# A new aim for the threshold search, forward sums in two parts, and an earlier copy of the spread inverses

**Trace summary.** One profiled execution on the slowest core, in us unless ns is written; L12 is line 12 of the kernel. 1 busy time (PEld: TensorE's weight loads), 2 busy tenths in 40 slices (PEclk: granted clock), 3 DMA queues, 4 the chain that ended last, 5 costly groups with the idle time before them and its releaser, 6 DMA issues. The chain is left out here.

```text
span 5823.2 us, 88724 instructions
## 1 busy us (share of the span) xinstructions
PE 3902.4 (67%) x22724; PEld 2210.2 (38%) x22724; DVE 3880.8 (67%) x16089; ACT 3159.7 (54%) x5196; POOL 1684.9 (29%) x1119
## 2 busy tenths in 40 slices
PE   6488887776537754775547667767764477577679
PEld 5344443334324432343224433433442234334434
DVE  2222223888678867886778768868886788688831
ACT  1011112787448744885448657856873487478710
POOL 0000001453224322442224234424431244244300
PEclk8788887667556765676656756765675567666789
DMA  2301011001100010001000110010001000100034
GB/s 93 123 37 44 37 44 49 21 17 33 33 11 17 24 42 15 16 21 44 18 11 17 32 35 21 21 43 21 21 21 42 16 16 21 47 21 16 25 127 137
DMA packets 135205, 210.95 MB, mean 36 GB/s; under 512 B 30265, under 2 KB 97349, under 8 KB 130117
## 3 DMA queue, kind: packets, MB, share of 16 engines
q1 hardware_dynamic: 85510, 154.09, 8.0%
q10 hardware_dynamic: 49120, 50.71, 2.5%
HBM read 151.53 MB, written 53.22 MB: 35 GB/s over the span
## 5 line engine op out<-in xcount | busy, mean ns | idle before, releaser
L882 POOL TENSOR_TENSOR near<-side,gap 128x512 f32<-128x512 fp8e4 (+14 forms) x480 | 1070.6, 2247 | 2236.0 <-DVE gap L1265 1500.8
L1044 ACT ACTIVATE junk<-gap,thr 128x512 fp8e4<-128x512 f32 (+14 forms) x960 | 1204.9, 1255 | 313.9 <-DVE thr L1164 272.4
L912 PE MATMUL at_ps_s<-at_kt,at_qt 32*128 32x512 f32 (+3 forms) x2560 | 979.1, 899 | 416.2 <-DVE gap L1132 374.6
L944 PE MATMUL at_ps_o<-pt,v_sb 128*32 128x128 f32 x8704 | 533.2, 323 | 677.2 <-ACT pt L1028 674.1
L1179 DVE MAX8 cand<-near 128x8 f32<-128x128 f32 (+20 forms) x5280 | 931.7, 252 | 79.5 <-POOL near L882 69.7
L1132 DVE TENSOR_SCALAR_CACHE_REDUCE gap<-at_ps_s 128x1024 f32<-128x1024 f32 (+7 forms) x768 | 670.5, 910 | 342.9 <-PE at_ps_s L919 184.1
L1028 ACT ACTIVATE pt<-at_ps_t 128x512 f32<-128x512 f32 x1088 | 629.0, 593 | 374.6 <-PE at_ps_t L932 374.0
L932 PE MATMUL at_ps_t<-at_id_sb,gap 128*128 128x128 f32 x4352 | 776.8, 317 | 0.0
L1044 ACT ACTIVATE side<-gap,thr 128x512 fp8e4<-128x512 f32 (+14 forms) x480 | 601.1, 1252 | 311.2 <-DVE thr L1169 289.9
L1056 ACT ACTIVATE exps<-gap 128x512 f32<-128x512 f32 (+14 forms) x480 | 529.7, 1150 | 382.1 <-DVE gap L1265 380.8
L1265 DVE SCALAR_TENSOR_TENSOR gap<-gap,cut,exps 128x512 f32<-128x512 f32 (+14 forms) x480 | 653.1, 1415 | 107.7 <-DVE flag L1228 76.0
(11 more groups left out here) (167 smaller groups left out, 3632.5 us busy)
## 6 DMA issues: line engine op xcount, KB each, us to landing
f_xt<-xt_d SPq DMA_DIRECT2D x128, 512.0 KB
qk_d<-qk SPq DMA_DIRECT2D x16, 1024.0 KB, 3.9
xin<-x SPq DMA_DIRECT2D x16, 512.0 KB, 4.0
xt_d<-xt ACTq DMA_DIRECT2D x16, 512.0 KB, 2.7
h_xt<-xt_d ACTq DMA_DIRECT2D x4, 2048.0 KB, 14.2
w_sb<-wqk SPq DMA_DIRECT2D x8, 1024.0 KB, 6.7
at_kt<-qk_d SPq DMA_DIRECT2D x8, 1024.0 KB, 6.7
at_qt<-qk_d SPq DMA_DIRECT2D x128, 64.0 KB, 2.8
```

What stands on the lines that cost most here:

```text
L882: nc.gpsimd.tensor_tensor(near[:, r % 2, 0:n], side[:, r, 0:n], gap_of(s, r, n), ALU.mult).then_inc(near_ready, 1)
L912: mm = pe.matmul(ps_s[:, ch % 2, k:k + w], qt[rows, s % 4], kt[rows, k0 + k:k0 + k + w], start=True, stop=not diagonal, skip_group_check=True)
L944: mm = pe.matmul(ps_o[HD * r:HD * (r + 1), 0:P], v_sb[:, j], pt[:, b % 2, bass.ts(r, P)], start=(j == 0), stop=(j == plan.tile[s]), skip_g ...
L1044: nc.scalar.activation(signs, gap_of(s, r, N), ACT.Sign, bias=thr[:, s % 3, r:r + 1], scale=-ODD, accum_out=sums[:, s % 2, n, r:r + 1], sa ...
```

**Timings so far.**

- time, median of 3 runs: 5817.07 us (5805.12 to 5820.57)
- profiled execution: 5824.95 us, span 5823.2 us
- TensorE matmul busy: 3902.4 us (67%)
- VectorE busy: 3880.8 us (67%)
- ScalarE busy: 3159.7 us (54%)
- GpSimd busy: 1684.9 us (29%)
- granted TensorE clock, mean: 0.693

**Reference program.**

```python
# x: 2048 tokens x 1024, 32 query heads in 8 groups of 4, head width 32
draft = q_rot @ k_rot.T, future keys masked
_, idx = top_k(draft, 205)                 # per row and head
scores = draft / sqrt(32), kept only at idx and at keys not in the future
attn_out = softmax(scores) @ v @ Wo.T
H = xn @ W.T + b                           # the "forward" sums
z = xn @ A ; p_mix = router(H[:, anchors, :8], z) @ LiMEs
out = x + attn_out + H + ((z * p_mix) @ Bmat) * 0.5      # xn = layernorm(x)
```

**Patch.** The aim of the search goes from 8.5 to 9.5 keys above 205. The nine forward products of a tile are issued in two parts: the first pair of scores that is left in the step, three products, the other pairs of scores, then five products and the bias. ScalarE copies the spread inverses right behind the four first probes (at the head of its list where there are none), and no longer behind the exponentials too.

```diff
-AIM = KEEP + 8.5
+AIM = KEEP + 9.5
...
-                def forward(t):
-
+                def forward(t, part, between):
+
+                    into = ps_x[:, 3 * P:4 * P]
+                    for piece in between:
+                        scores(*piece)
+                    if part:
+                        for c in range(3, C):
+                            pe.matmul(into, f_xt[:, t % 2, c], f_weights[:, c], start=False, stop=False, skip_group_check=True)
+                        pe.matmul(into, f_zp[:, t % 2], f_bias[:], start=False, stop=True, skip_group_check=True).then_inc(f_summed, 1)
+                        return
                     pe.wait_ge(f_tile_in[t % 2], PRIMED + 32 * (T // 2) * g + 32 * (t // 2) + 32)
                     if t == 0:
                         pe.wait_ge(f_weights_in, PRIMED + 32 * g + 32)
                     pe.wait_ge(f_read, PRIMED + T * g + t)
                     pe.wait_ge(share_ready, PRIMED + NB * g + t)
                     pe.wait_ge(flag_read, PRIMED + SE * g + (plan.search0[t] if t >= 1 else 0))
-                    into = ps_x[:, 3 * P:4 * P]
-                    for c in range(C):
+                    for c in range(3):
                         pe.matmul(into, f_xt[:, t % 2, c], f_weights[:, c], start=(c == 0), stop=False, skip_group_check=True)
-                    pe.matmul(into, f_zp[:, t % 2], f_bias[:], start=False, stop=True, skip_group_check=True).then_inc(f_summed, 1)
...
-                    for piece in ahead:
-                        scores(*piece)
                     if 0 <= k - 1 < T:
-                        forward(k - 1)
+                        forward(k - 1, 0, ahead[:1])
+                        forward(k - 1, 1, ahead[1:])
+                    else:
+                        for piece in ahead:
+                            scores(*piece)
...
+                        if 0 <= k - 2:
+                            at = R if here else 0
+                            probes[0][at:at] = [lambda: copy_share(k - 2)]
...
-                        if n == 0 and 0 <= k - 2 < NB:
+                        if n == 0 and k - 2 == NB - 1:
                             copy_share(k - 2)
```

**Forecast.** VectorE was taken to set the pace of a pipeline of 16 query tiles per head. 5817 - 143 (fewer bisections) - 45 (order) = 5629 us; predicted 5625 us, range 5455 to 5775.

**Outcome.** The edit saved 5.0% of the run time.

The changed kernel took 5526.3 us (median of 4 runs, 5514.43 to 5534.07) against 5814.9 us before (5805.12 to 5820.57): ratio 0.9504, 95% interval 0.9481 to 0.9526. That is 288.6 us less. Its profiled execution has a span of 5528.6 us at a mean granted TensorE clock of 0.683.

What follows compares the result with a forecast made beforehand.

Steps and rivals of the forecast that it cites:

- The number of bisections: VectorE's fallback: two bisections expected instead of four, not necessarily of the same tiles, 323 - 180 = 143 us saved.
- the terms of the order: TensorE's 56 stage waits for the copied share: copying earlier saves 78 us at most, about 45 after losses.
- crowded parts: Rows where one part holds too many candidates, so VectorE bisects; expected somewhat commoner at aim 9.5.
- low misses: Third probe landing below the 0 to 23 keys above the cut; expected to fall to about a third.
- 1.6 us of fixed time a step: Bisection step of 2.35 us less its 0.75 us counting pass; 124 x 1.6 = 198 of 323 us.
- 90 us for each that stays: Cost on VectorE of each of the two bisections expected at aim 9.5, 180 us together.
- The strongest way to a slower kernel: Crowded parts and high misses rise: five or more wide bisections, about 100 us each, 5950 us; slower overall 0.11.
- high misses: Third probe landing more than 23 keys above the cut; their rise was part of the 5950 us case.
- 1.4 us of split work a step in 56 steps: Three eighths of TensorE's forward sum, fitted in while last scores wait for VectorE's buffer; 78 us at most.
- losses where the forward part delays the scores: Deduction from the order's 78 us at most, leaving about 45 us.

**Why the prediction was right, and which of its terms were off.**

The prediction was 5625 us, in a range of 5455 to 5775, faster with a chance of 0.86. Measured were 5526.3 us, faster by 5.0%, 99 us under the forecast and inside the range. The direction held, and so did both mechanisms: fewer bisections, each of which costs nearly its full length, and TensorE's forward sums moved into time in which it waited. The number of bisections, their cost and the terms of the order were off. (The prediction's own sum gives 5629 us. It starts from 5817 us, where the kernel before took 5812.6 us beside the kernel with the new aim alone; this and the rounding to 5625 nearly cancel. The pipeline begins at 965 us in the trace of before and not at 700, which no term rests on.)

- **The main cause is the aim, through the fallback.** A bisection is the slow search in 31 steps that VectorE makes for a tile and head when the quick search misses. With the aim at 9.5 and nothing else changed, the kernel took 5591.9 us against 5812.6, which is 220.7 of the 288.6 us. Bisections fell from four to one. The three that went took 65, 89 and 73 us in the trace of before, and in these stretches TensorE worked 6.0 us together, ScalarE 2.9 us and GpSimd none. So hardly anything hides a bisection, and the sum of their stretches, 227 us, is close to the gain. That they are called by a count outside 0 to 23 above 205 was shown at an aim of 8.5: with the test for crowded parts left out, all four ran (5763.6 us, one run). That the counts of the three that went were too low, not too high, is argued from their going when the aim rose; no run read the counts themselves.

- **The number of bisections was the term most off.** The prediction took low misses down to about a third, added some for crowded parts, and so counted two where one ran; it booked 143 us for what measured 220.7. That number can't be read from a profile. It depends on the drawn rows: at 8.5 there were four, at 9.5 one, and at 11.5 two, both of widths that had none before. This term is 78 of the 99 us by which the forecast missed; the order, below, is the other 21. The third was an estimate that no row gave, so how near the count came is luck in part: had one of the three stayed, the time would be some 65 to 89 us longer (an estimate from the stretches above), close to the forecast.

- **One bisection was given the wrong width.** The prediction paired the first start of a group (1585.2 us) with its narrowest form (512 keys) and derived 1.6 us of fixed time a step. The bisection at 1585 us is 768 wide, so the step is 2.35 us with a pass of 1.01 and 1.34 fixed. The four come to 73 + 65 + 89 + 73 = 300 us, not 323. (The last is of 512 keys like the second and still took 7 us more; why is open.) This error made the start of the sum too high, and it was partly hidden by taking 90 us for each that stays: the one that stayed takes 73 us, and the four have a mean of 75.

- **The strongest way to a slower kernel did not come.** It was that crowded parts and high misses would rise to five bisections. At 9.5 none was added. At 11.5, the middle of the 24 places, two new wide ones came (114 and 84 us) and the kernel took 5655.4 us, 129 us more than at 9.5. The danger that a higher aim brings new bisections was real; at 9.5 and with these inputs it cost nothing.

- **The order brought more than expected.** The forecast was 45 us, with 78 as the most. With the aim at 8.5 the new order alone gave 5752.5 us, 60.1 us less than before; at 9.5 it gave 65.6 us (5591.9 - 5526.3). The early copy of the spread inverses (the "share") alone gave 36.5 us, and the split of the forward sums 29.1 us on top. The path was the one forecast. Over the run, from the aim alone to the whole change, TensorE waits less for the copied share (192.9 to 84.2 us), ScalarE waits less for turned blocks (372.0 to 301.7 us), and VectorE waits 51 us less for its probes (215.0 to 163.8 us). The two profiled executions lie 59.3 us apart, so this last wait is most of the gain. The prediction's 1.4 us of split work a step in 56 steps was sound in kind, but it credited nothing by itself to the copy, which alone, taken first, is over half of this gain.

- **The delay of scores is real, and the early copy is what takes it away.** The prediction took off 33 us (78 - 45) for losses where the forward part delays the scores. In the whole change that term is about 5 us: VectorE's two kinds of waits for scores were 184.3 and 99.2 us with the aim alone and 187.2 and 101.4 us with the whole change. Without the early copy the loss is large. With the split but the copy left behind the three exponentials, the kernel took 5691.7 us, 99.8 us more than with the aim alone: TensorE's wait for the share was 410.1 us instead of 192.9, and the larger of VectorE's two waits for scores was 315.3 us instead of 184.3. The two edits can't be priced apart: the copy is worth 36.5 us without the split and 165.4 us with it (5691.7 - 5526.3).

The Trainium skill, "Perfetto Trace Analysis", section "Optimization Strategy", advises to find the gaps of the engine that one optimizes for and what instruction ends them. This case agrees for the order: the gain shows in VectorE's waits and not in its share of busy time, which stayed at 67%.

**What to carry to other kernels.**

A rare fallback that only one engine runs, and that all others wait for, is priced as its full stretch times its count. A constant that sets its odds may weigh more than a reordering: here 220.7 us against 65.6 us. Run the neighbouring values, since the count hangs on the data, and treat a value that wins on one set of inputs as not shown for others. When work is moved in front of what the pacing engine needs, move its own inputs forward too, in the same change: the same split cost 100 us without the earlier copy and gained 29 us with it. Before a duration is divided by a group's form, narrow the view to that instance.

**What the runs showed of the hardware that was not expected.**

The split of the forward sums goes with a lower granted TensorE clock. With the aim at 9.5 the mean in the profiled run was 0.704 with the aim alone and 0.703 with the early copy added; with the split it was 0.687 (late copy) and 0.683 (the whole change). At 8.5 it was 0.693 before and 0.681 with the new order. TensorE's busy time rose from 3906.2 us (aim and early copy) to 4069.2 us (the split added) for the same 22724 matmuls. In steady stretches of 2900 us (us; busy us and instructions of TensorE's matmuls, its weight loads, VectorE, ScalarE and GpSimd; granted clock; DMA share; GB/s), first the aim alone, then the whole change:

```profile
2400.00:5300.00 2900.00, 1969.95 (x13041) 1135.00 (x13033) 2279.73 (x9965) 2052.35 (x3329) 1134.53 (x750) 0.67 0.09 27
```

```profile
2300.00:5200.00 2900.00, 2133.54 (x13186) 1217.76 (x13186) 2302.35 (x9986) 2091.33 (x3340) 1158.18 (x750) 0.64 0.08 27
```

So a TensorE that looks busier, 74% instead of 70% of the span, did no more work; part of it is the same work at a lower clock.

One step shows where. With the early copy but the forward sums in one piece, TensorE waits 2.46 us from 2351.3 us on and then makes scores, sums and eight records of turned blocks. The stretch of these eight, with the granted clock as the third number from the end:

```profile
2360.50 1.09 PE L932 MATMUL at_ps_t<-at_id_sb,gap 128*128 128x128 f32 x8
```

```profile
2360.50:2361.60 1.10, 1.09 (x9) 0.85 (x8) 1.10 (x6) 0.41 (x1) 1.10 (x2) 1.00 0.13 15
```

In the whole change the same eight start at 2358.16 us, 2.3 us earlier (0.3 us of this is that the whole step lies earlier), and take 1.95 us:

```profile
2358.16:2360.11 1.95, 1.95 (x13) 1.63 (x16) 1.95 (x9) 0.60 (x1) 1.95 (x2) 0.54 0.41 124
```

The clock rises to 1.00 at about 2360 us in both (0.65 from 2360.0 to 2360.2 us and 1.00 behind it with the sums in one piece; 0.58 from 2359.8 to 2360.0 us and 1.00 behind it in the whole change). The work moved forward and the rise did not, so the turned blocks ran at 0.54 instead of 1.00. In this step that takes back some 0.9 us (1.95 - 1.09) of the 2.3 us by which they start earlier. Over the whole run the turned blocks' records took 868.5 us with the split and 796.3 without. What the lower clock costs the kernel was not measured; the 29 us of the split are what is left after it. No run varied the clock by itself.
